# Graph attention and message passing on one core: the mask added to the scores before the exponential, on VectorE, in place of a minimum after it

**Trace summary.** One profiled execution on the slowest core, in us unless ns is written; L12 is line 12 of the kernel. 1 busy time (PEld: TensorE's weight loads), 2 busy tenths in 40 slices (PEclk: granted clock), 3 DMA queues, 4 the chain that ended last, 5 costly groups with the idle time before them and its releaser, 6 DMA issues. The chain is left out here.

```text
span 2206.7 us, 24153 instructions
## 1 busy us (share of the span) xinstructions
PE 1871.1 (85%) x8461; PEld 913.9 (41%) x8461; DVE 1713.1 (78%) x2417; ACT 1408.9 (64%) x2069; POOL 444.3 (20%) x262
## 2 busy tenths in 40 slices
PE   4768989898997979789897998979899797989785
PEld 1423454434543455333553344433454335443432
DVE  1787888798887988688886988868887788869813
ACT  1786578564885758666685757857487475867411
POOL 1001130232112130131302313022211313012112
PEclk9658989998898989989898998989899897998888
DMA  6321422122211233013221231212321123300000
GB/s 171 84 96 68 92 72 96 68 67 67 95 58 65 62 86 124 14 65 90 82 96 69 54 81 67 77 69 67 73 99 49 68 58 86 124 14 27 1 19 20
DMA packets 56492, 156.74 MB, mean 71 GB/s; under 512 B 9376, under 2 KB 21536, under 8 KB 56352
## 3 DMA queue, kind: packets, MB, share of 16 engines
q1 hardware_dynamic: 51888, 138.33, 21.4%
q0 software_dynamic: 4480, 16.78, 2.0%
HBM read 87.70 MB, written 17.04 MB: 47 GB/s over the span
## 5 line engine op out<-in xcount | busy, mean ns | idle before, releaser
L687 ACT ACTIVATE scores<-scores,negmax 128x1024 f32<-128x1024 f32 x512 | 586.2, 1146 | 306.3 <-DVE negmax L871 305.6
L840 DVE TENSOR_TENSOR ground<-ground,edge 128x1024 f32<-128x1024 f32 x512 | 684.5, 1395 | 102.9 <-ACT ground L664 102.5
L871 DVE CUSTOM_DVE_ANT_0 scores<-SP,bias 128x1024 f32<-128x1024 f32 x512 | 613.0, 1221 | 121.1 <-PE SP L449 81.0
L664 ACT ACTIVATE ground<-SP 128x1024 f32<-128x1024 f32 x512 | 497.7, 1028 | 268.4 <-PE SP L386 267.4
L449 PE MATMUL SP<-kst,qst 96*128 96x512 f32 x1024 | 483.5, 568 | 91.8 <-DVE negmax L871 86.7
L386 PE MATMUL SP<-qst,kst 97*128 97x512 f32 x1024 | 375.1, 478 | 62.2 <-issue 40.3
L402 PE MATMUL GB<-ground,vals 128*32 128x512 f32 x2048 | 291.2, 642 | 47.6 <-DVE ground L840 46.9
L449 PEld LDWEIGHTS SP<-kst,qst 96*128 96x128 f32 x1024 | 210.6, 223 | 275.1 <-DVE negmax L871 184.1
L386 PEld LDWEIGHTS SP<-qst,kst 97*128 97x128 f32 x1024 | 179.8, 203 | 303.8 <-ACT ground L664 192.9
L513 PE MATMUL GB<-edge,turned 128*128 128x512 bf16 x512 | 155.5, 386 | 14.8 <-POOL x1c L1107 9.1
L1058 POOL TENSOR_SCALAR small<-mv 128x4 f32<-128x4 f32 x16 | 12.2, 765 | 685.4 <-DVE mv L814 685.4
(11 more groups left out here) (117 smaller groups left out, 2126.6 us busy)
## 6 DMA issues: line engine op xcount, KB each, us to landing
adj_n<-in_adj SPq DMA_DIRECT2D x64, 512.0 KB, 3.3
qst<-scores SPq DMA_DIRECT2D x192, 128.0 KB, 2.3
kst<-adj_t SPq DMA_DIRECT2D x128, 128.0 KB, 2.4
turned<-in_adjT SPq DMA_DIRECT2D x32, 512.0 KB, 4.6
xT<-in_xT SPq DMA_DIRECT2D x8, 1024.0 KB, 8.4
kst<-x1c SPq DMA_DIRECT2D x64, 128.0 KB, 2.4
adj_t<-in_adjT SPq DMA_DIRECT2D x16, 512.0 KB, 3.9
x1c<-in_adjT SPq DMA_DIRECT2D x16, 512.0 KB, 4.3
```

The costliest lines, as they stand in the source:

```text
L664: act.activation(probs[q % PSLOTS][:, 2 * hp:2 * hp + 2, :], SP[p % 2][:, :].rearrange("p (h n) -> p h n", h=2), ACT.Exp).then_inc(s["prob ...
L687: act.activation(scores[u % SLOTS][:, :], scores[u % SLOTS][:, :], ACT.Exp, scale=-1.0, bias=negmax[:, h, t:t + 1], accum_out=rowsum[:, h, ...
L840: dve.tensor_tensor(tile, tile, bc(edge[:, t, j % NH * HALF:(j % NH + 1) * HALF], [P, 2, HALF]), ALU.min).then_inc(s["prob_masked"], 1)
L871: dve.tensor_tensor_reduce(out=scores[u % SLOTS][:, :], in0=SP[u % 2][:, :], in1=bias[t % 2][:, :], scale=-1.0, scalar=-NEG_INF, op0=ALU.a ...
```

**Timings so far.**

- median of 3 runs: 2203.05 us (2202.09 to 2208.07)
- profiled execution, span: 2206.7 us (no time of its own is listed beside the three runs)
- PE busy: 1871.1 us, 85%
- DVE (VectorE) busy: 1713.1 us, 78%
- ACT (ScalarE) busy: 1408.9 us, 64%
- POOL (GpSimd) busy: 444.3 us, 20%
- granted TensorE clock, mean: 0.890

**Task.**

```python
q = (x @ Wq + bq).reshape(b, n, H, HD)        # b 8, n 1024, H 8, HD 32
k = (x @ Wk + bk).reshape(b, n, H, HD)
v = (x @ Wv + bv).reshape(b, n, H, HD)
scores = jnp.einsum('bnhd,bmhd->bhnm', q, k) * scale
mask = (adj == 0)[:, None, :, :]
scores = jnp.where(mask, jnp.float32(-jnp.inf), scores)
attn = jax.nn.softmax(scores, axis=-1)
h = jnp.einsum('bhnm,bmhd->bnhd', attn, v).reshape(b, n, d)
h = h @ Wo + bo
y = h + x
```

**Change tried.** VectorE reads the score pair from PSUM, adds `edge - 2^60` (0 on an edge, -2^60 elsewhere) and writes the sum to the `probs` buffer; ScalarE then takes the exponential in place in SBUF, which gives 0 off the edges. The order of the two engines is thereby exchanged: TensorE's next scores wait for VectorE, its products with the values wait for ScalarE, and the wait for a free `probs` buffer passes from ScalarE to VectorE.

```diff
                                 if p >= 2:
-                                    pe.wait_ge(s["prob_made"], p - 1)
+                                    pe.wait_ge(s["prob_masked"], p - 1)
...
                             k, tw = w // NT, w % NT
-                            pe.wait_ge(s["prob_masked"], 2 * (w + 1))
+                            pe.wait_ge(s["prob_made"], 2 * (w + 1))
...
                                 if update:
-                                    pe.wait_ge(s["prob_made"], PAIRS)
+                                    pe.wait_ge(s["prob_masked"], PAIRS)
...
                             q = j * NT + t
-                            if q >= PSLOTS:
-                                act.wait_ge(s["pv_done"], q - PSLOTS + 1)
                             for hp in range(2):
                                 p = 2 * q + hp
-                                act.wait_ge(s["st_ps"], p + 1)
-                                act.activation(probs[q % PSLOTS][:, 2 * hp:2 * hp + 2, :],
-                                               SP[p % 2][:, :].rearrange("p (h n) -> p h n", h=2), ACT.Exp).then_inc(s["prob_made"], 1)
+                                tile = probs[q % PSLOTS][:, 2 * hp:2 * hp + 2, :]
+                                act.wait_ge(s["prob_masked"], p + 1)
+                                act.activation(tile, tile, ACT.Exp).then_inc(s["prob_made"], 1)
...
                         for t in range(NT):
+                            q = j * NT + t
+                            if q >= PSLOTS:
+                                dve.wait_ge(s["pv_done"], q - PSLOTS + 1)
                             for hp in range(2):
-                                p = (j * NT + t) * 2 + hp
-                                dve.wait_ge(s["prob_made"], p + 1)
-                                tile = probs[(j * NT + t) % PSLOTS][:, 2 * hp:2 * hp + 2, :]
-
-                                dve.tensor_tensor(tile, tile, bc(edge[:, t, j % NH * HALF:(j % NH + 1) * HALF], [P, 2, HALF]),
-                                                  ALU.min).then_inc(s["prob_masked"], 1)
+                                p = 2 * q + hp
+                                dve.wait_ge(s["st_ps"], p + 1)
+
+                                dve.scalar_tensor_tensor(probs[q % PSLOTS][:, 2 * hp:2 * hp + 2, :],
+                                                         bc(edge[:, t, j % NH * HALF:(j % NH + 1) * HALF], [P, 2, HALF]), EDGE,
+                                                         SP[p % 2][:, :].rearrange("p (h n) -> p h n", h=2),
+                                                         ALU.subtract, ALU.add).then_inc(s["prob_masked"], 1)
```

**Forecast.** It took VectorE as the busiest engine of the attention stage, with TensorE nearly as full. Per stage -9 + 8 + 2 + 1 = +2 us, times eight about +16 us, gave 2219 us, range 2160 to 2262 us.

**Effect.** Run time went up by 0.56%.

The kernel after the change takes 2217.98 us (median of 4 runs, 2213.03 to 2219.14) against 2203.95 us (the kernel before, now the median of 4 runs): a ratio of 1.0056, with a 95% interval of 1.0043 to 1.0070, so it is slower, by 0.6%. The profiled execution took 2219.14 us, its span is 2217.4 us, 10.7 us more than the span before.

What follows compares the result with a forecast made beforehand.

Steps and rivals of the forecast that it cites:

- VectorE gets back about 71 us: Attention stage: replacing the SBUF minimum (684.5 us) by a PSUM pass (613.0 us) saves VectorE about 71 us, 9 a stage.
- The gaps that TensorE's work opens on VectorE grow by 8 us a stage: Attention stage: projections (13 us) and the reciprocals' row (4 us) open VectorE gaps, against 9.3 us idle before: +8 a stage.
- the handshake costs 2 us: Attention stage: hand-overs between TensorE and VectorE at almost equal pace cost perhaps 2 us more a stage.
- One more microsecond at the end of the stage: End of each attention stage: one exponential adds 1 us.
- ScalarE stays off the path: Attention stage: ScalarE's exponential, 1030 ns from PSUM, moves behind VectorE and stays off the path.
- The way to the other side, 2132 us if the gaps stay: Attention stage: VectorE's gaps stay, TensorE losing its masked-tile waits; the 71 us come through, 2132 us; chance of faster 0.35.
- the sum, +2 us a stage: Each attention stage: -9 + 8 + 2 + 1 = +2 us, about +16 us over eight stages.

**Why the prediction was right.**

**The main cause.** Two effects of the one change nearly cancel. The pass on VectorE no longer contends with GpSimd: with a pass of the same price and one SBUF input, in the old order of the engines (ScalarE takes the scores out of PSUM, VectorE works behind it) and with the mask left out, the kernel took 2148.66 us, 55.8 us less than the 2204.45 us before beside it. The exchange of the engines costs about 69 us, the distance from there to the 2217.98 us of the change: VectorE now takes each score pair out of one of two PSUM buffers itself and has no reserve of finished exponentials when TensorE turns to a projection or to the products. Holding back TensorE in the old order, with the same unmasked pass, so that at most three pairs were in flight up to VectorE's output, cost 62.5 us by itself (2211.16 us).

**TensorE's clock may hold a part of the 69 us.** With the reserve gone TensorE waits for VectorE, and behind some of these waits its granted clock fell. In the fourth stage of the kernel after, two waits of 1.15 and 0.40 us are followed by 3.4 us at half of the clock (1.2 GHz); at the same distance into the stage the unmasked pass in the old order kept TensorE busy and the clock at 2.4 GHz (a row of TensorE's timeline after; then these 3.4 us in the kernel after and in the other, with the busy times of PE, PEld, DVE, ACT and POOL and, behind them, the granted clock, 1.00 for 2.4 GHz):

```profile
966.86 0.73 PE L386 MATMUL SP<-qst,kst 97*128 97x512 f32 x2 [1.15 <-DVE ground L840]
...
968.34:971.74 3.40, 3.40 (x13) 1.05 (x12) 1.86 (x2) 3.07 (x4) 0.00 (x0) 0.50 0.02 5
...
942.90:946.30 3.40, 3.40 (x20) 1.21 (x22) 3.40 (x7) 3.18 (x6) 0.25 (x2) 1.00 0.00 0
```

Besides the stretch at half clock at the start of every stage, which both have, the kernel after has such a second one in six of its eight stages, the other kernel in none. Within the eight stages together TensorE was at half clock for 151 us before, 135 us after, and 104 us with the unmasked pass in the old order. Time at half clock can lose at most half of itself, so by this estimate the 31 us between the last two explain at most 16 of the 69 us. The change also had 16 us less of it than the kernel before, worth at most 8 us. No run separates the clock from the waits themselves.

Point by point:

- *VectorE gets back about 71 us.* Right in direction, too small: the pass fell from 684.5 to 595.0 us, 89.5 us or 11.2 us a stage where 9 were forecast. The forecast borrowed the price of another masked pass out of PSUM, 1221 ns each and 613.0 us for as many. One pass came out nearly so, at 1215 ns; but successive passes overlap more here, and the time covered is 595.0 us. The forecast gave no reason why the minimum was the longer one. The reason is GpSimd: the minimum's median was already 1212 ns, as against 1214 ns after; only its tail, up to 5582 ns beside GpSimd's work, went away.
- *The gaps that TensorE's work opens on VectorE grow by 8 us a stage, and the handshake costs 2 us.* Right in kind, and also a little too small: the idle time ahead of the pass grew from 102.9 to 196.0 us, 11.6 us a stage. In the 96 us of one stage that the forecast was read from it went from 9.3 to 18.3 us, where 17, and 2 for the handshake, were forecast. The gap beside a late projection came out as forecast: 13 us for eight projections are 1.63 us each, and it measured 1.68 us. But it had been 1.09 us before: the reserve was used up by then and TensorE worked without a break, so a projection already cost VectorE much of its length. Over the seven stages with projections the gaps beside the last four of a stage grew from 20.6 to 41.6 us, and those beside the first four, which the reserve used to carry, from 15.9 to 61.0 us. The rest of the growth lies in units without one; in the last graph's stage, which has none, every second unit now takes 2.64 us for 2.27 us.
- *One more microsecond at the end of the stage.* The last exponential does come behind VectorE now, but the first one comes behind it too. Against the unmasked pass in the old order, the time from the end of the last pass to the end of the normalisation rose by 8.6 us over the eight stages (15.1 to 23.7), and the time to the first pass fell by 8.9 us (52.1 to 43.2). The forecast saw one half of it.
- *ScalarE stays off the path.* Right for the pass itself: 1056 ns in place against 1028 ns from PSUM, and TensorE's products wait for it only 6.8 us over the run.
- *The way to the other side, 2132 us if the gaps stay.* This did not happen: the gaps grew by 93.1 us. The old order with an undisturbed, unmasked pass came near that time, 2148.66 us. It is the time of another change: one that takes the contention away without moving VectorE to the PSUM buffers.

So the sum, +2 us a stage, held (the stages grew by 9.3 us together, 1.2 us each). The mechanism was the one forecast, with a shorter pass eaten up by new gaps, but that the number came so close is in part luck: the gain was too small by 2.2 us a stage and the gaps and the handshake together by 1.6 us, and the two errors cancel. The forecast had no term for TensorE's clock, and it matters at this size: before, the two stages with a mean granted clock of 0.88 took 111.4 and 111.5 us, two with 0.92 took 108.9 us.

What stays open: the wait added in the old order is not the very coupling of the new order, and the 7 us between the two runs (2211.16 and 2217.98 us) were not divided further. Nor is it shown that a kernel with the new order and a larger reserve would be faster; none was tried.

**What to carry to other kernels.**

Before an engine is moved to the head of a chain, look at what queue stood ahead of it: an engine that is nearly full and works off a backlog in SBUF can lose more by being tied to two PSUM buffers than a shorter instruction gives it, when the producer has long blocks of other work (here some 69 us against 55.8 us). Compare the mean of an instruction with its median: where the mean stands well above, look for what ran beside the long ones, and try to take that away by itself. Here the pass with one SBUF input in the old place was worth 55.8 us, and the same price in the new place nothing. The pass in the old place left the mask out, so it shows what the contention cost and is not yet a kernel to use.

**What the runs showed of the hardware.**

A minimum of VectorE over two SBUF operands (1212 ns in the median) was stretched to 5.48 us beside a GpSimd addition of 4.54 us, while a pass with one operand in PSUM and one with a constant as second operand stayed within 1223 ns beside the same work. GpSimd gained as well: its subtraction of the low parts of the keys fell from 1694 to 1296 ns in the mean with the change.

VectorE's minimum against a constant in fp32, in the form that also writes an accumulator, takes 1216 ns for 1024 elements, no less than the minimum with a second tensor.
